# FFN2 with W2 as stationary operand and 512 tokens streaming, residual in blocks of 32 tokens, no attention output over DRAM, FFN1 bursts with four early tiles

### What is the reference?

```python
xn = _layernorm(x, axis=-1)
# attention: 16 heads of 16 features, q = k = v = xn, causal
w = jnp.einsum('bhqd,bhkd->bhqk', q, k) / jnp.sqrt(hd)      # causal mask, softmax
attn = jnp.einsum('bhqk,bhkd->bhqd', w, v)
# FFN, hidden 1024; m1 and m2 are products of single tokens of xn, one pair per batch
h = xn @ W1.T + scale * (xn @ m1.T) + b1
h = jax.nn.gelu(h, approximate=False)
ffn = h @ W2.T + scale * (h @ m2.T) + b2
out = x + attn + ffn
```

### What was edited?

- FFN2 takes 128x128 tiles of W2 as stationary operand and streams 512 tokens. A batch has 96 matmuls of 512 columns instead of 192 of 256. The result lies in PSUM with features on partitions. `BETWEEN` is gone; `BEHIND` has pieces of 7 matmuls (p2 to p5, p11 to p16), of 5 together with a transpose of xn (p6 to p9) and of 6 (p17).
- `acc` holds the residual so that partition 32j+r is token r of a block of 32 and features 32j to 32j+31 of a half t; it is loaded and stored in runs of 32 features, by four DMAs each time. `add_ffn` is a transpose in 32x32 blocks (512 wide) and an addition. A group now has every other head of a half, and `evac_o` adds its result to `acc` at once. `store_o`, `load_o`, `add_o` and the special ending are gone.
- FFN1 of chunk 0 has its first tile behind p0 and seven behind p1 (all eight behind p1 in the first batch). Four gelu buffers instead of two; four tiles of chunk 0 are copied out early, two of chunk 1. `evac_o` comes behind the splits in p1 and p10.
- W2 is split in two halves, in p17 and p0. Other VectorE work is moved: b2 is added in p5 and p7, W1 split in p13.
- Stores and loads of q and k: the first batch has no small first group; `load_stacks` has 6 DMAs instead of 3.

The diff, cut:

```diff
-BETWEEN = {
-    2: [("ffn2", 0, 0, 0, 12, 0)],
-    11: [("ffn2", 1, 0, 0, 12, 0)],
+BEHIND = {
+    0: [("ffn1", 0, 0, 1)],
+    1: [("ffn1", 0, 1, MT)],
+    2: [("ffn2", 0, 0, 0, 7)],
+    3: [("ffn2", 0, 0, 7, 14)],
+    4: [("ffn2", 0, 0, 14, 21)],
+    5: [("ffn2", 0, 0, 21, 24), ("ffn2", 0, 1, 0, 4)],
+    6: [("ffn2", 0, 1, 4, 9), ("xn", 0)],
...
+    9: [("ffn2", 0, 1, 19, 24), ("xn", 3)],
+    10: [("ffn1", 1, 0, MT)],
+    11: [("ffn2", 1, 0, 0, 7)],
...
+    17: [("ffn2", 1, 1, 18, 24)],
 }
+FIRST = {**BEHIND, 0: [], 1: [("ffn1", 0, 0, MT)]}
+BURSTS = (1, 10)
...
-LN_STATS, LN_RSTD, LN_APPLY, ADD_B2 = 2, 3, (3, 4), (7, 9)
-SCALE_ODD, ADD_M1, SPLIT_XT, SPLIT_M1, ADD_M2, COPY_V, SPLIT_M2 = 10, 10, 11, 12, 15, 16, 0
+LN_STATS, LN_RSTD, LN_APPLY, ADD_B2 = 2, 3, (3, 4), (5, 7)
+SCALE_ODD, ADD_M1, SPLIT_XT, SPLIT_M1, ADD_M2, COPY_V, SPLIT_M2 = 10, 10, 11, 13, 15, 16, (17, 0)
...
-EARLY = 2
+EARLY = (4, 2)
+GELUS = 4
...
             def load_acc(b):
-                sp.dma_start(acc[:, b % 2, :, :], x[b, :, :].rearrange("(t p) d -> p t d", p=P)).then_inc(acc_in, 16)
+                for j in range(QUARTERS):
+                    sp.dma_start(acc[VW * j:VW * (j + 1), b % 2, :, :, :],
+                                 x[b, :, :].rearrange("(a r) (t j c) -> j r t a c", r=VW, t=DT, j=QUARTERS)[j])\
+                      .then_inc(acc_in, 16)
...
+            def store_acc(b, half, t):
+                sp.wait_ge(o_added, 2 * (GROUPS * b + 2 * t + 1) + half + 1)
+                sp.wait_ge(ffn_added, 2 * DT * b + DT * half + t + 1)
+                rows = slice(BANK // VW * half, BANK // VW * (half + 1))
+                for j in range(QUARTERS):
+                    sp.dma_start(out[b, :, :].rearrange("(a r) (t j c) -> j r t a c", r=VW, t=DT, j=QUARTERS)[j, :, t, rows, :],
+                                 acc[VW * j:VW * (j + 1), b % 2, t, rows, :]).then_inc(out_stored, 16)
...
             load_w1()
             sp.wait_ge(xn_ready, 1)
             store_even(0)
-            sp.wait_ge(pair_ready, 1)
-            store_heads(0, 0, GH, group0_out)
-            sp.wait_ge(group0_out, 16 * STORE_DMAS)
+            store_heads(0, 0)
             load_stacks(0, 0)
             load_even(0)
+            load_stacks(0, 1)
...
                 scored(SEQ * b + NS)
                 load_stacks(b, 2)
                 if more:
                     if b:
-                        sp.wait_ge(out_stored, 32 * b)
+                        sp.wait_ge(out_stored, 16 * OUT_DMAS * b)
                     load_acc(b + 1)
...
-                    act.wait_ge(g_split, done - 1)
-                    act.activation(gelu[:, m % 2, :], work[:, bank, :], ACT.Gelu,
+                    act.wait_ge(g_split, done + 1 - GELUS)
+                    act.activation(gelu[:, m % GELUS, :], work[:, bank, :], ACT.Gelu,
...
-                    last = pe.matmul(work[:, bank, 0:D], gg[:, m, tok], w[:, m, :],
+                    last = pe.matmul(work[:, bank, :], w[:, m, cols], gg[:, m, :],
                                      start=n == 0, stop=n == FFN2_PASSES - 1)
+                    if (c, t, n) == (1, 1, FFN2_PASSES // 2 - 1):
+                        last.then_inc(w2_half_free, 1)
...
-                dve.wait_ge(o_stored[half], 16 * GH * (slot // NS))
-                dve.tensor_tensor(o_norm[:, half, :, :], o_t[:, :, 0:HD],
-                                  rden[:, :, :].broadcast_to([P, BANK // VW, HD]), ALU.mult).then_inc(o_normed, 1)
+                link(dve.tensor_tensor(o_norm[:, :, :], o_t[:, :, 0:HD],
+                                       rden[:, :, :].broadcast_to([P, BANK // VW, HD]), ALU.mult))
+                part = acc[:, b % 2, g // 2, BANK // VW * half:BANK // VW * (half + 1), HD * (g % 2):HD * (g % 2 + 1)]
+                dve.tensor_tensor(part, part, o_norm[:, :, :], ALU.add).then_inc(o_added, 1)
...
-                part = acc[:, b % 2, TB * c + tb, :]
-                dve.tensor_tensor(part, part, work[:, bank, 0:D], ALU.add).then_inc(work_free[bank], 1)
-                evacuated("ffn2", b, c, tb)
+                dve.transpose(o_sb[:, :], work[:, bank, :]).then_inc(work_free[bank], 1)
+                evacuated("ffn2", b, c, t)
+                part = acc[:, b % 2, t, CHUNK // VW * c:CHUNK // VW * (c + 1), :]
+                dve.tensor_tensor(part, part, o_sb[:, :].rearrange("p (a c) -> p a c", c=VW), ALU.add)\
+                   .then_inc(ffn_added, 1)
...
+                    if p == SPLIT_M2[0] and more:
+                        dve.wait_ge(w2_half_free, b + 1)
+                        split_m2(0)
+                    if p not in BURSTS and not end:
+                        evac_slots()
+                    if p == SPLIT_M2[1] and b:
+                        split_m2(1)
```

More of the change, by code:

```diff
@@ L120, in _uses, with early_before, work_of, heads_of @@
+GELUS = 4
+def early_before(b, c):
+    return sum(EARLY) * b + sum(EARLY[:c])
+def work_of(b, p):
+    for what, *arg in (BEHIND if b else FIRST)[p]:
+        if what != "xn" or b + 1 < B:
+            yield what, b + (what == "xn"), *arg
+def heads_of(g):
+    return slice(2 * GH * (g // 2) + g % 2, 2 * GH * (g // 2 + 1), 2)
 def _uses():
     pieces = [("xn", 0, u) for u in range(XT_USES)]
[L124 to L127, removed]
@@ L128, in _uses @@
-    bank, had, end = {}, [0, 0], {}
[L129 to L137, removed]
+    for b in range(B):
+        for p in range(PAIRS):
+            for what, of, *key in work_of(b, p):
+                if what == "ffn1":
+                    pieces += [(what, of, key[0], m) for m in range(*key[1:])]
+                elif what == "xn" or key[3] == FFN2_PASSES:
+                    pieces.append((what, of, *key[:2]))
@@ L138, in _uses @@
+    bank, had, end = {}, [0, 0], {}
+    for piece in pieces:
+        what, b, *key = piece
+        at = sum(key) % 2 if what == "ffn1" else key[1] if what == "ffn2" else key[0] % 2 if b == 0 else 0
+        bank[piece] = at, had[at]
+        had[at] += 1
+        end[piece] = len(end)
     return {piece: (*bank[piece], end[piece]) for piece in bank}
 USE = _uses()
-assert len(USE) == XT_USES * B + B * (2 * MT + 2 * TB)
-STACK_DMAS = 1 + GH // 2
+assert len(USE) == XT_USES * B + B * (2 * MT + 2 * DT)
@@ L290, in load_o @@
[L290 to L297 removed]
+                sp.wait_ge(pair_out[g // 2], 16 * STORE_DMAS * (b + 1))
@@ L523, in _ @@
                         scores_of(slot + 2)
-                    if slot < ALL:
+                    end = (b, p) == (B - 1, PAIRS - 1)
+                    if not end:
                         times_v(slot)
                         times_v(slot + 1)
-                    for what, of, *arg in work_of(BETWEEN, b, p):
-                        ffn2(of, *arg)
                     if slot + 3 < ALL:
                         scores_of(slot + 3)
-                    if b == B:
-                        pe.wait_ge(o_evac[1], GROUPS * B)
-                        for t in range(TB):
-                            last = pe.transpose(scores[:, 0, P * t:P * (t + 1)], o_sb[:, P * t:P * (t + 1)], ident[:, :])
-                        last.then_inc(last_ready, 1)
-                    for what, of, *arg in work_of(BEHIND, b, p):
+                    for what, of, *arg in work_of(b, p):
                         if what == "ffn1":
@@ L542, in _ @@
                             transpose_xn(of, *arg)
+                    if end:
+                        times_v(slot)
+                        times_v(slot + 1)
         @block.vector
@@ L606, in scale_odd, with split_pieces @@
                 link(dve.tensor_scalar(odd[:, :, :], rows, scale_sb[:, 0:1], None, ALU.mult))
-            def split_pieces(hi, lo, full, done):
-                n = hi.shape[1] // PIECES
-                pieces = [slice(n * i, n * (i + 1)) for i in range(PIECES)]
+            def split_pieces(hi, lo, full, done, count=PIECES):
+                n = hi.shape[1] // count
+                pieces = [slice(n * i, n * (i + 1)) for i in range(count)]
                 for cols in pieces:
@@ L771, in _ @@
                                 split_pair(of, 0)
-                    if more and ("xn", XT_USES - 1) in BEHIND[p]:
-                        split_pair(b + 1, 1)
-                    for half in range(2):
-                        at, later = ADD_O[half] if b < B - 1 or b == B - 1 and p < LAST_ADD_O[1] else (LAST_ADD_O[half], 0)
-                        if p == at and 0 <= b - later < B:
-                            add_o(b - later, half)
-                    if p == SPLIT_M2 and 0 < b < B:
-                        split_m2()
+                    if b == 0 and p == BURSTS[0]:
+                        for t in range(DT):
+                            add_b2(0, t)
+                    if p in BURSTS or end:
+                        evac_slots()
                     if more:
+                        if p == BURSTS[1]:
+                            split_pair(b + 1, 1)
                         if p == LN_STATS:
```

260 lines of the change are left out of this document (94 added, 166 removed), and 20 rows, old and new, of the table BEHIND.

### What did one profiled run look like?

How to read it: one execution, slowest core, us unless ns; L and a number is a source line. 1 busy time by engine, 2 the same in 40 slices (tenths; PEclk the granted TensorE clock), 3 DMA queues, 4 the chain that set the end, 5 groups by cost and what they waited for, 6 DMA issues and landing times.

```text
span 922.2 us, 17555 instructions
## 1 busy us (share of the span) xinstructions
PE 855.3 (93%) x7044; PEld 483.4 (52%) x7044; DVE 641.6 (70%) x1293; ACT 686.3 (74%) x737; POOL 198.2 (21%) x264
## 2 busy tenths in 40 slices
PE   1689999999999999999999999999999999999997
PEld 1255644656455464555646465455645556465564
DVE  7877687767877497765967768677687758772242
ACT  0558788787777777788777877878787787778875
POOL 1102122121322212122121322212123121312211
PEclk9989999999999999999999999999999999999999
DMA  4936256371573625545354635536266461542203
GB/s 133 319 114 193 71 171 195 107 208 22 163 215 116 178 75 160 161 138 155 105 170 121 173 120 170 190 75 197 56 175 193 141 175 61 128 120 75 62 3 97
DMA packets 210033, 126.92 MB, mean 138 GB/s; under 512 B 137056, under 2 KB 178208, under 8 KB 208928
## 3 DMA queue, kind: packets, MB, share of 16 engines
q1 hardware_dynamic: 209952, 125.80, 46.8%
HBM read 83.89 MB, written 41.88 MB: 136 GB/s over the span
## 4 chain that ended last, share of the span: by engine, by line
PE 61%; DVE 24%; ACT 9%; POOL 2%; issue 2%; DMA 2%; SPq 0%; DVEq 0%; ACTq 0%
PE o_ps L470 19%; PE work L485 17%; PE work L498 13%; PE scores L450 11%; ACT probs L402 8%; DVE w_lo L616 4%; DVE w_hi L613 3%; DVE xn L577 3%; DVE w L634 2%; DVE stats L558 2%; POOL probs L394 2%; PE work L510 2%; DVE xt_lo L616 1%; DVE o_sb L668 1%; DVE acc L706 1%
## 5 line engine op out<-in xcount | busy, mean ns | idle before, releaser
L402 ACT ACTIVATE probs<-scores 128x1024 f32<-128x1024 f32 x576 | 555.6, 1024 | 148.8 <-PE scores L450 148.6
L394 POOL TENSOR_SCALAR_AFFINE_SELECT probs<-probs 128x512 f32<-128x512 f32 x256 | 195.6, 781 | 713.2 <-ACT probs L402 713.2
L470 PE MATMUL o_ps<-probs,v_ones 128*32 128x512 f32 (+3 forms) x3072 | 283.9, 494 | 10.9 <-POOL probs L394 4.8
L450 PE MATMUL scores<-q_stack,k_stack 64*128 64x512 f16 (+3 forms) x1536 | 186.7, 331 | 20.3 <-ACT probs L402 11.9
L470 PEld LDWEIGHTS o_ps<-probs,v_ones 128*32 128x32 f32 x3072 | 82.3, 109 | 145.2 <-issue 109.4
L498 PE MATMUL work<-w_hi,g_hi 128*128 128x256 f32 x512 | 155.9, 304 | 0.0
L498 PE MATMUL work<-w_lo,g_hi 128*128 128x256 f32 x512 | 146.1, 285 | 0.0
L498 PE MATMUL work<-w_hi,g_lo 128*128 128x256 f32 x512 | 145.8, 285 | 0.0
L450 PEld LDWEIGHTS scores<-q_stack,k_stack 64*128 64x128 f16 x1536 | 52.2, 94 | 153.9 <-ACT probs L402 102.5
L498 PEld LDWEIGHTS work<-w_hi,g_hi 128*128 128x128 f32 x512 | 96.9, 189 | 44.3 <-issue 41.3
L485 PE MATMUL work<-xt_hi,w_hi 128*128 128x512 f32 x256 | 105.1, 410 | 14.8 <-DVE gelu L713 14.7
(11 more groups left out here) (49 smaller groups left out, 591.4 us busy)
## 6 DMA issues: line engine op xcount, KB each, us to landing
q_stack<-q_dram SPq DMA_DIRECT2D x32, 512.0 KB, 4.9
k_stack<-k_dram SPq DMA_DIRECT2D x64, 256.0 KB, 5.1
q_dram<-xt_pair SPq DMA_DIRECT2D x30, 512.0 KB, 4.8
xn<-x SPq DMA_DIRECT2D x16, 512.0 KB, 5.4
w<-w1t SPq DMA_DIRECT2D x8, 1024.0 KB, 8.8
even<-even_dram SPq DMA_DIRECT2D x8, 1024.0 KB, 5.3
xt_w<-w2t SPq DMA_DIRECT2D x8, 1024.0 KB, 5.8
acc<-x SPq DMA_DIRECT2D x8, 1024.0 KB, 6.8
```

What stands on the lines that cost most here:

```text
L394: pool.affine_select(out=blk, in_=blk, compare_op=ALU.is_ge, fill=0.0, base=0, pattern=[[0, GH], [1, P]], channel_multiplier=-1).then_inc( ...
L402: act.activation(probs[:, slot % RING, 2 * half:2 * half + 2, :].rearrange("p h q -> p (h q)"), scores[:, half, :], ACT.Exp, scale=EXP_SCA ...
L450: last = pe.matmul(scores[:, half, h * BANK + at:h * BANK + at + n], k_stack[rows, g % 2, half, kb * P:(kb + 1) * P], q_stack[rows, g % 2, ...
L470: last = pe.matmul(o_ps[VW * j:VW * (j + 1), half, q0 % BANK:q0 % BANK + n], v_ones[:, kb, GH * g + j, :], probs[:, slot % RING, j, at:at ...
```

### What were the times without the change?

| | |
|---|---|
| median of 3 runs | 925.1 us (924.62 to 926.16) |
| the profiled execution's own time | 923.95 us |
| its span | 922.2 us |
| TensorE busy | 855.3 us (93%) |
| ScalarE busy | 686.3 us (74%) |
| VectorE busy | 641.6 us (70%) |
| GpSimd busy | 198.2 us (21%) |
| mean granted TensorE clock | 0.996 |

### What happened to the run time?

The edit saved 3.1% of the run time.

The changed kernel takes 896.07 us (median of 4, 895.43 to 896.97) against 924.86 us for the kernel before beside it; the ratio is 0.9688, 95% interval 0.9671 to 0.9704. Forecast was 903.5 us, with a range of 895 to 917. The profiled execution took 896.7 us, with a span of 894.9 us: 27.3 us less span than before, where 21 were forecast.

The account below looks back on a forecast made before the run. TensorE was taken to bound the kernel, with a floor of 4.61 us a pair. Seven periods -24.9 us, head +1.6, tail +1.2, last batch +1.1, rounded -21 us, gave 903.5 us; 80% range 895 to 917.

Parts of the forecast that it names:

- Part 1: FFN2's shape: matmuls of 512 columns 0.227 us apart, 26.5 to 24.6 us a batch; pairs with 7 take 4.76 us.
- Part 2: Pairs behind a burst, p2 and p11: a wait for exponentials replaces the removed piece, so each stays at 6.17 us.
- Part 3: FFN1 bursts: p10 14.4 us, p1 12.9, p0 4.61; early-copy wait goes, splits fit by 0.8 us.
- Part 4: TensorE stalls: 0.86 us behind evac_o and some 0.4 behind layernorm go; 0.45 and 0.24 behind GpSimd's masks stay.
- Part 5: VectorE's work: net about +37 us, 85 us a batch of some 106, on average hidden under TensorE.
- Part 6: DMAs: the residual's load lands 24 to 25 us after p2 begins, costing 0, or 3 us a batch at upper bound.
- (e): Residual's load in short runs lands about 40 us after p2's begin: slower by 100 us, 1000 us; chance 0.07.
- Part 7: Head and tail: head +1.6 us (-1.5 to +4), tail +1.2 us (0 to +3), last batch +1.1 us.
- (a): Whole kernel as forecast, 897 to 909 us, with an unknown 0.7 us a batch either way; chance 0.55.
- (b): VectorE becomes late at a thin place, 1 to 1.5 us a batch: 911 to 915 us; chance 0.17.
- (c): More gain from GpSimd waits and head, 7 us: 894 to 897 us; p2 and p11 waits stay; chance 0.08.
- (d): No gain: FFN2 matmuls take 0.28 us, not 0.227, 5 us a batch, 925 to 940 us; chance 0.07.

Follow-up runs that it names:

- the last runs: Changed kernel with 5 FFN2 matmuls before p11's second scores: 892.81 us; before p2's too, with three early tiles: 888.97 us; also even rows loaded first: 886.64 us.

### Why was the prediction right, and where its sizes were off?

**Direction and mechanism held, the size less so.** The time lies 1 us inside the fast end of the range: the gain is 28.8 us by the medians, where 21.4 were forecast, and a period is 105.60 us, where 106 to 107 were named. What was missed is mainly a wait that the forecast had called lasting.

**Part 1** held: pairs with 7 matmuls are 4.75 us (386.44 to 391.19), forecast 4.76; p3 to p9 as a whole were forecast at 14.3 + 19.0 = 33.3 and took 33.21. The floor of 4.61 us was shown by leaving matmuls out. The long stream is worth less than expected: 3 us, not 10; two streams of 256 under the same tile cost 0.05 us more a pair, where the sum had 0.09. The new FFN2 keeps FFN1's distance of 0.227 us: p2's piece of 7 from 384.63 to 386.44 takes 1.81 us, where 7 x 0.227 + 0.19 = 1.78. By the Trainium skill ("TensorE: Matmul & The Clock Gate", Back-to-back issue gap), about 131 ns a matmul in a sustained stream, I estimate the piece 0.7 us shorter; the trace disagrees for this operand type.

**Part 2** held: p2 and p11 take 6.23 us, forecast 6.17, with the 1.24 us of waits on exponentials that I had placed there.

**Part 3** was right in its result (p0 and p1 17.58 us, forecast 17.5), and wrong where it says that the splits fit by 0.8 us. That slack was read only at the end of the splits. The room was 0.05 us, at another place of the same chain, and the runs with added copies show it. Had one VectorE instruction more stood there, p1 would have grown by its full time. p10 was the term mis-sized: 14.4 us from 48 matmuls at 11.5, measured 14.05, of which the burst is 11.1. I had put the stretch of before, which held jumps at bank changes, where 48 x 0.227 = 10.9 and a start would have done: 0.35 us a batch, 2.5 us.

**Part 4** held for the 0.86 us (-6.7 us by itself, forecast -6) and for layernorm's wait. The step that failed is that the 0.45 and 0.24 us behind GpSimd's masks stay: no matmul of the changed kernel has such a wait. That is 0.7 us a batch by the forecast's own term, 4.9 us in all. The traces show most of the reason, which I had not looked at: how long the masks take depends on what VectorE does beside them. Kernel before, two masks of p3 in the first batch, then two of p3 in the second with VectorE's instruction beside them:

```profile
66.93 1.22 POOL L394 TENSOR_SCALAR_AFFINE_SELECT probs<-probs 128x512 f32<-128x512 f32 x2 [22.83 <-ACT probs L402]
...
176.13 2.20 POOL L394 TENSOR_SCALAR_AFFINE_SELECT probs<-probs 128x512 f32<-128x512 f32 x2 [16.54 <-ACT probs L402]
176.41 1.43 DVE L682 TENSOR_TENSOR acc<-acc,o_tok 128x1024 f32<-128x1024 f32 x1
```

Only the first batch has no `add_o` there, and it has neither the wait (p3 4.60 us instead of 5.06) nor the long masks. `add_o` is gone in the changed kernel, and its two masks of p3 take 1.22 us. In the run with FFN2 put back before the second scores of p2 they take 1.22 us too, and no matmul of p3 waits for GpSimd, so the missing `BETWEEN` piece isn't the reason. In p10 it was `add_b2`, in every batch; before, then the changed kernel, which has it in p5 and p7:

```profile
429.65 2.20 POOL L394 TENSOR_SCALAR_AFFINE_SELECT probs<-probs 128x512 f32<-128x512 f32 x2 [3.39 <-ACT probs L402]
430.00 1.35 DVE L662 TENSOR_TENSOR acc<-acc,b_sb 128x1024 f32<-128x1024 f32 x1
...
419.75 1.67 POOL L361 TENSOR_SCALAR_AFFINE_SELECT probs<-probs 128x512 f32<-128x512 f32 x2 [3.53 <-ACT probs L369]
```

The second scores of p10 come 2.40 us behind the first instead of 3.11. The masks are 0.53 us shorter, and they start 0.10 us into the pair instead of 0.28. That second, smaller part is what pairs of 4.75 us give, since they leave ScalarE and GpSimd a little ahead: when pairs were put back to the floor, with one matmul left out and with FFN2 before p11's second scores, 0.2 to 0.4 us came back in p10 and p1. No run moved `add_b2` or `add_o` alone, so the split between the two parts is read from the traces and not tried.

**Part 5** held in sum (+34.6 us of VectorE, forecast +37), and on average it is hidden.

**Part 6** held: the acc load takes 7.15 us to issue and has landed by 21.9 us after p2's begin (402.14 - 380.21), before the 24 to 25 that I had put; it delays VectorE by 0.8 us and the kernel by nothing. Rival (e) had its point of decision at 29 us. Loaded in long runs the time is 896.04 us; whether short runs cost the DMA engines something inside, no run shows.

**Part 7.** In the two traces the head costs 2.9 us, not 1.6. I had named the even rows' delay (3 us) and then let the moved `evac_o` pay for it; VectorE's wait for them grew from 2.5 to 6.2 us, and loading them first gave 3.9 us. But how large the miss is stays open: the kernel before with the split moved has the same head as the kernel before, and its first p2 starts at 62.62 us instead of 60.47, and the changed lists spread over 61.0 to 64.1. With the medians' 28.8 us in place of the traces' 27.3, I estimate the head at +1.4. The end and last batch cost 0.7 us, not 2.3: the last stores take 3.8 us from the last addition to the end, not 5.2.

So by the traces: 2.9 - 30.9 + 0.7 = -27.3 against 1.6 - 24.9 + 2.3 = -21. A batch was forecast at 106.65 us and took 105.60; of this 1.05 us two thirds are GpSimd's waits and one third is p10. Over seven batches that is 7.3 us, less 1 us because the first batch of before was shorter than the seven periods of 110.2 that I had counted.

**The rivals.** (a) missed by a microsecond at its fast end. (b) didn't come, but the thin place was thinner than priced, and that it held was luck: nothing in the forecast had looked at the buffers. (c) has the time in its range of 894 to 897 us, which was given 0.08, and named GpSimd's waits as what could still go. But it counted on the head too, which didn't get shorter; p10 and the end made up for that, and this too is luck. The idle time of p2 and p11, which it took as fixed, can be bought off in part, as the last runs show. (d) and (e) fell.

### What carries over to other kernels?

Find the shortest loop that a stage must run through (here scores, two exponentials, `times_v`: 4.61 us), and put work only where TensorE would wait in it: the same FFN1 tile cost nothing in one pair and 1.4 us in the next. Price a matmul by distances of starts, never by mean durations. When an engine seems to have slack, follow each of its outputs to all who wait for it, buffers and banks included; add a useless instruction there to see whether the slack exists. When a wait is expected to stay, look at how long the instruction behind it takes in each place: the masks took 1.22 us in one batch and 2.20 in the next.

### What did the runs show of the hardware that was not expected?

- Two GpSimd masks of 128x512 took 1.22 us with no VectorE instruction, a transpose or layernorm's statistics beside them, 1.67 beside an addition of 512 columns, and 2.20 beside an addition of 1024 columns (the additions have two operands in SBUF). Where a mask was under way first, VectorE's instruction got longer instead: `evac_o`'s multiplication took 0.83 us at 394.30 in the changed kernel, and 0.42 to 0.43 alone. The pattern is read from the traces; no run was made for it.
- Two streams of 256 columns under the same stationary tile cost 0.05 us a pair of slots more than seven of 512, so 0.007 us for each split, half of what alternating tiles had suggested.
- SyncE needs 7.15 us to issue 8192 runs of 128 B in four DMAs, and 12.1 us in the head with other transfers under way, beside 0.6 us for the same bytes in long runs. The queue behind them waits for so long.
- VectorE's low-part subtractions of W1 grew from 749 to 901 ns in the mean and xt's from 781 to 845, while the layernorm's application fell from 495 to 419 ns, with unchanged instructions. What they share their time with changed, GpSimd's masks above all; the cause wasn't tried.
